# Second attention layer: value projection by quads of heads, partly moved ahead, and plain float32 products

## What was changed

It acts on layer 1. The values of four heads (a quad) are made by one group of six matmuls of 512 columns with weights cut per quad (`v4`), where before a pair of heads took six of 256 columns. Those of the past tile are made for all 16 heads in the gap, where fills stood, but for two matmuls; those of the own tile in the first four head steps. They are kept whole in plain float32. Queries and keys are kept in plain float32 too, and are made two heads off. Scores are one plain float32 matmul in place of three float32r ones, and the context is two in place of four. DVE makes both halves of the context, and its low halves of values and probabilities and two of the three steps on queries and keys are gone. The weight ring has ten places for eight, and eight of them first hold the value weights.

```diff
-RING, STAGING, LANDINGS = 8, 4608, 10
+RING, STAGING, LANDINGS = 10, 4608, 10
...
+def late_steps():
+    return [([("qk", j + 2)] if j + 2 < H else []) + ([("wo", j // 2)] if j % 2 else []) for j in range(1, H)]
...
+ALL_V = [("v4", n) for n in range(DC * QUADS)]
+BESIDE_RING = ("qk", 2)
+LATE_STEPS = late_steps()
+RING_ORDER = ALL_V + [("qk", 0), ("qk", 1)] + [piece for step in LATE_STEPS for piece in step]
+assert len(ALL_V) + 2 == RING
...
+        for n, piece in enumerate(RING_ORDER[:RING]):
+            plan.setdefault(("moe", 0, 14 + 2 * n // 5), []).append(("att", L, *piece))
+        plan["gap", 0, 0] = [("att", L, *BESIDE_RING)]
+        for n, step in enumerate(LATE_STEPS):
+            if step:
+                plan["att", L, n - 1] = [("att", L, *piece) for piece in step]
...
+        def quad_bank(q, t): return bank[6 if t == 0 and q % 2 else 5]
+        def quad(t, q): return (V_past, V_own)[t][:, 4 * HD * q:4 * HD * q + 4 * HD]
...
                         less(0, qkn).then_inc(qk_ready, 1)
                     else:
-                        q_rest = wrote(less(0, P))
-                        less(P, S)
-                        dve.wait_ge(dve_step, q_rest)
-                        v.tensor_tensor(QKl[:, a:a + P], qk_bank(g)[:, qkn:qkn + P],
-                                        QKl[:, a:a + P].bitcast(F32), ALU.add).then_inc(qk_ready, 1)
+                        v.tensor_tensor(QK32[:, a:a + P], qk_bank(g)[:, qkn:qkn + P], QK32[:, a:a + P], ALU.add)\
+                            .then_inc(qk_ready, 1)
...
+                    if L == 1:
+                        dve.wait_ge(ctx_done, g + 1)
+                        link(v.tensor_scalar(Ch[:, a:a + P], ctx_bank[:, 0:P], 1.0, None, ALU.mult))
+                        v.tensor_tensor(Cl[:, a:a + P], ctx_bank[:, 0:P], Ch[:, a:a + P].bitcast(F32), ALU.subtract)\
+                            .then_inc(ctx_ready, 1)
+                        return
...
+                    qk_low(0)
+                    qk_low(1)
+                    masked_scores(0)
+                    normalise(0)
+                    qk_low(2)
+                    masked_scores(1)
+                    normalise(1)
+                    qk_low(3)
+                    context_low(0)
+                    for j in range(2, H + 1):
+                        if j < H:
+                            masked_scores(j)
+                        context_low(j - 1)
+                        if j < H:
+                            normalise(j)
+                        if j + 2 < H:
+                            qk_low(j + 2)
+                        if j == 3:
+                            residual(OWN)
+                    return
...
+                    qk_high(0)
+                    v_quad(3, 0)
+                    v_quad(0, OWN)
+                    round_weights("att", L, -1)
+                    qk_high(1)
+                    exponentials(0)
+                    qk_high(2)
+                    exponentials(1)
+                    qk_high(3)
+                    for j in range(1, H + 1):
+                        probsT_high(j - 1)
+                        if 2 <= j < H:
+                            exponentials(j)
+                        if 2 <= j < H - 2:
+                            qk_high(j + 2)
+                        if j < QUADS:
+                            v_quad(j, OWN)
+                        if j == 1:
+                            round_weights("att", L, 0)
+                        round_weights("att", L, j)
+                    return
...
+            def values(q, t, these=range(3 * DC)):
+                low = wait_hT_high(3, t)
+                parts = [weights("att", 1, "v4", DC * q + c) for c in range(DC)]
+                pe.wait_ge(v_hi, quad_made(q, t) - (q == 0 if t else q > 0))
+                for n in these:
+                    kind, c = divmod(n, DC)
+                    if kind == 2:
+                        pe.wait_ge(*low)
+                    token, half = ((0, 1), (0, 0), (1, 0))[kind]
+                    last = nc.tensor.matmul(quad_bank(q, t)[:, :], hT(c, P * t, P)[token], parts[c][half],
+                                            start=n == 0, stop=n == 3 * DC - 1, skip_group_check=True)
+                if 3 * DC - 1 in these:
+                    last.then_inc(v_done, 1)
...
+                    if L == 1:
+                        pe.wait_ge(qk_ready, g + 1)
+                        after(pe, probs_ready, g - 1)
+                        a = 512 * (g % 2)
+                        nc.tensor.matmul(score_bank(g)[:, P:P + S], QK32[:, a:a + P], QK32[:, a + P:a + P + S],
+                                         start=True, stop=True).then_inc(scores_done, 1)
+                        return
...
+                    if L == 1:
+                        q, a = divmod(j, 4)
+                        pe.wait_ge(v_hi, quad_made(q, OWN) + 1)
+                        for t in range(TILES):
+                            last = nc.tensor.matmul(ctx_bank[:, 0:P], quad(t, q)[:, HD * a:HD * a + HD],
+                                                    PT32[:, S * (g % 2) + P * t:S * (g % 2) + P * t + P],
+                                                    start=t == 0, stop=t == TILES - 1)
+                        last.then_inc(ctx_done, 1)
+                        return
...
+                    project_qk(0)
+                    values(QUADS - 1, 0, range(2 * DC, 3 * DC))
+                    values(0, OWN)
+                    project_qk(1)
+                    scores(0)
+                    project_qk(2)
+                    scores(1)
+                    project_qk(3)
+                    transpose_probs(0)
+                    values(1, OWN)
+                    context(0)
+                    for j in range(2, H):
+                        transpose_probs(j - 1)
+                        scores(j)
+                        if j == 2:
+                            project_out(0)
+                        context(j - 1)
+                        if j + 2 < H:
+                            project_qk(j + 2)
+                        if j < QUADS:
+                            values(j, OWN)
+                        project_out(j - 1)
+                    keep_warm(2, bank[2])
+                    transpose_probs(H - 1)
+                    keep_warm(2, bank[2])
+                    context(H - 1)
+                    keep_warm(3, bank[2])
+                    project_out(H - 1)
+                    return
...
                     keep_warm(3, bank[4])
                     transpose_z(3, 0)
-                    keep_warm(4, bank[4])
-                    gla_turn(1)
-                    keep_warm(2, bank[4])
+                    keep_warm(3, bank[7])
+                    values(0, 0, range(0, 2))
+                    gla_turn(1, (0,))
+                    values(0, 0, range(2, 4))
+                    values(1, 0, range(0, 2))
+                    gla_turn(1, (1,))
+                    values(1, 0, range(2, 4))
                     gla_output(1)
-                    project_v(1, 0, 0, wait_hT_high(3, 0))
-                    keep_warm(3, bank[1])
-                    project_v(1, 1, 0)
+                    values(0, 0, range(4, 6))
+                    values(1, 0, range(4, 6))
+                    values(2, 0, range(0, 4))
                     transpose_z(3, 1)
-                    keep_warm(4, bank[1])
+                    values(2, 0, range(4, 6))
+                    values(3, 0, range(0, 4))
```

More of the change, by code:

```diff
@@ L126, in weight_schedule @@
     for L in range(2):
-        at = {piece: ("att", L, n - 3) for n, step in enumerate(ATT_STEPS) for piece in step}
-        for n, piece in enumerate(ATT_ORDER):
-            if L == 0:
+        if L == 0:
+            at = {piece: ("att", L, n - 3) for n, step in enumerate(ATT_STEPS) for piece in step}
+            for n, piece in enumerate(ATT_ORDER):
                 where = ("start", 0, n) if n < START else at[piece]
-            else:
-                where = ("moe", 0, 14 + n // 2) if n < RING else at[piece]
-            plan.setdefault(where, []).append(("att", L, *piece))
+                plan.setdefault(where, []).append(("att", L, *piece))
+            continue
+        for n, piece in enumerate(RING_ORDER[:RING]):
[4 more added lines that the diff above has]
+                plan["att", L, n - 1] = [("att", L, *piece) for piece in step]
     early = moe_pieces(0, " ".join(f"{g}g {g}u {g}d" for g in FIRST_GROUPS))
@@ L144, in weight_schedule @@
     return plan
-PARTS = ("start", 0), ("att", 0), ("moe", 0), ("att", 1), ("moe", 1)
+PARTS = ("start", 0), ("att", 0), ("moe", 0), ("gap", 0), ("att", 1), ("moe", 1)
 SCHEDULE = weight_schedule()
@@ L153 @@
                | {p for p in ORDER if p[:2] == ("moe", 0) and p[2] in FIRST_GROUPS}
-               | {p for w in SCHEDULE if w[:2] == ("att", 1) for p in SCHEDULE[w] if p[2] in ("wv", "wo")})
+               | {p for w in SCHEDULE if w[:2] == ("att", 1) for p in SCHEDULE[w] if p[2] == "wo"})
```

(124 more changed lines are left out.)

26 lines of the change are left out of this document (11 added, 15 removed).

## What the kernel has to compute

```python
x = L0_attn_x                                        # (4, 256, 256)
x = x + 0.5 * ffn(layernorm(x), ...)                 # layer L = 0
x = x + gla(layernorm(x), W_qkv, W_out)              # linear attention with cumulative sums
x = x + 0.5 * ffn(layernorm(x), ...)                 # layer L = 1, the same weights

def ffn(x, ...):                                     # H = 16 heads of HD = 128, D = 256
    h = rmsnorm(x, ln1_w)
    q, k, v = (h @ w for w in (wq, wk, wv))          # (256, 16, 128) each
    attn = softmax(where(causal, q @ k.T / sqrt(128), -1e9))
    x = x + (attn @ v) @ wo
    h = rmsnorm(x, ln2_w)
    return x + routed_experts(h, top 6 of 16) + shared_expert(h)
```

## The kernel as it stood

| | before |
|---|---|
| time, median of 3 runs | 260.36 us (260.13 to 260.57) |
| the profiled execution | 261.61 us, its span on the slowest core 259.8 us |
| PE busy | 248.6 us (96%) |
| DVE busy | 188.6 us (73%) |
| ACT busy | 157.5 us (61%) |
| POOL busy | 173.0 us (67%) |
| DMA | 32.29 MB, mean 124 GB/s |

### Profiler output for the unedited kernel

The page is one execution under the profiler, slowest core; times in us unless marked ns, Lnnn a source line. Parts: engine busy times, 40 slices in busy tenths (PEclk is TensorE's granted clock), DMA queues, the critical chain, the costliest instruction groups (busy, mean ns, idle before and its releaser), DMA issues.

```text
span 259.8 us, 5510 instructions; the slowest of 8 cores (257.5 to 259.8 us)
## 1 busy us (share of the span) xinstructions
PE 248.6 (96%) x1837; PEld 229.7 (88%) x1837; DVE 188.6 (73%) x657; ACT 157.5 (61%) x404; POOL 173.0 (67%) x150
## 2 busy tenths in 40 slices
PE   8699999999998999999999999889999999999995
PEld 2498999999997699999999975579999999599994
DVE  2478878787887577555488978778988888566553
ACT  2459778786856469765546724246677776374551
POOL 2649899999976068999714853123999995078550
PEclk9999999999999999999999999999999999999999
DMA  6955558666354214678732450001545345105000
GB/s 142 286 171 143 162 150 241 180 187 165 118 148 150 69 51 143 203 192 248 221 82 81 104 142 1 3 0 44 160 154 150 103 131 194 45 16 167 3 0 20
DMA packets 15723, 32.29 MB, mean 124 GB/s; under 512 B 1744, under 2 KB 2384, under 8 KB 15696
## 3 DMA queue, kind: packets, MB, share of 16 engines
q1 hardware_dynamic: 15552, 31.74, 42.0%
q10 hardware_dynamic: 144, 0.20, 0.2%
HBM read 31.80 MB, written 0.13 MB: 123 GB/s over the span
## 4 chain that ended last, share of the span: by engine, by line
PE 66%; DVE 21%; ACT 7%; DMA 3%; issue 2%; POOL 0%; SPq 0%; DVEq 0%; ACTq 0%
PE bank L1145 43%; PE bank L1309 5%; ACT bank L584 4%; PE bank L1265 4%; DMA raw<-att_dram 3%; DVE QK L801 3%; DVE work L836 3%; PE bank L1373 3%; PE bank L1185 3%; DVE bank L819 2%; PE bank L1276 2%; DVE Vl L790 2%; DVE Cl L854 2%; PE bank L1162 2%; PE bank L1396 1%
## 5 line engine op out<-in xcount | busy, mean ns | idle before, releaser
L459 POOL TENSOR_TENSOR ring_l<-raw,ring_h 128x512 fp32r<-128x512 f32 (+1 forms) x82 | 114.9, 1416 | 34.7 <-ACT ring_h L558 32.9
L558 ACT ACTIVATE ring_h<-raw 128x512 fp32r<-128x512 f32 (+1 forms) x67 | 45.4, 694 | 7.2 <-DMA raw<-att_dram 6.8
L1145 PE MATMUL bank<-ring_h,hT 128*128 128x256 f32 (+1 forms) x200 | 36.0, 301 | 0.0
L584 ACT ACTIVATE bank<-bank,nmax 128x256 f32<-128x256 f32 (+1 forms) x48 | 19.7, 411 | 25.5 <-DVE nmax L819 25.5
L911 DVE SCALAR_TENSOR_TENSOR work<-work,bank 128x192 f32<-128x192 f32 (+2 forms) x54 | 15.7, 332 | 23.4 <-ACT work L638 23.4
L1145 PEld LDWEIGHTS bank<-ring_h,hT 128*128 128x128 f32 x200 | 30.2, 189 | 0.1
L459 POOL TENSOR_TENSOR kept_l<-raw,kept_h 128x768 fp32r<-128x768 f32 (+3 forms) x18 | 29.6, 1656 | 0.8
L1145 PE MATMUL bank<-kept_h,hT 128*128 128x384 f32 (+3 forms) x144 | 28.2, 317 | 0.0
L1145 PE MATMUL bank<-hT,ring_h 128*128 128x256 f32 x188 | 27.5, 282 | 0.0
L1265 PE MATMUL bank<-QK 128*128 128x128 f32 (+1 forms) x144 | 24.9, 298 | 0.2 <-DVE QK L809 0.2
L1145 PEld LDWEIGHTS bank<-hT,ring_h 128*128 128x128 f32 x188 | 24.6, 190 | 0.0
(11 more groups left out here) (163 smaller groups left out, 596.4 us busy)
## 6 DMA issues: line engine op xcount, KB each, us to landing
raw<-att_dram SPq DMA_DIRECT2D x68, 256.0 KB, 3.1
raw<-gu_dram SPq DMA_DIRECT2D x18, 384.0 KB, 3.7
raw<-dn_dram SPq DMA_DIRECT2D x10, 384.0 KB, 3.3
raw<-gu_dram SPq DMA_DIRECT2D x4, 256.0 KB, 3.5
raw<-dn_dram SPq DMA_DIRECT2D x2, 256.0 KB, 4.1
raw<-gu_dram SPq DMA_DIRECT2D x1, 368.0 KB, 4.3
raw<-gu_dram SPq DMA_DIRECT2D x1, 352.0 KB, 5.0
front<-front_dram ACTq DMA_DIRECT2D x1, 194.0 KB, 3.2
```

Source lines behind the costliest of these rows:

```text
L459: nc.gpsimd.tensor_tensor(lo, raw_place(n), hi.bitcast(F32), ALU.subtract)\
L558: nc.scalar.activation(place(piece)[0], raw_place(n), ACT.Copy).then_inc(act_rounded, 1)
L584: last = nc.scalar.activation(score_bank(g)[:, a:b], score_bank(g)[:, a:b], ACT.Exp, bias=nmax[:, q:q + 1], scale=-1.0, accum_out=rsum[:, ...
L1145: last = nc.tensor.matmul(o, a, b, start=start and n == 0, stop=stop and n == len(hi + lo) - 1, skip_group_check=not (start and stop))
```

## Timing with the edit

Change in run time: +1.9%.

The kernel after takes 265.29 us (median of 4 runs, 265.13 to 265.33) against 260.3 us before: 4.99 us slower, a ratio of 1.019 with a 95% interval of 1.0172 to 1.0207. The profiled execution after took 265.27 us, its spans lie between 262.0 and 263.4 us (median of the cores 262.7 us, before 258.0 us), and the granted clock is at least 0.998 on every core, as before. In the runs of the experiments some cores show a granted clock near 0.98 in many executions of every kernel, before's too, so spans, stretches and steps are read there on cores at a clock of 1.00.

What follows compares the result with a forecast made beforehand. PE's matmuls and an equally long loop through masking, exponentials and normalisation bound later heads at 2.75 us. Gains of 6.5, 0.3 and 0.5 us less 3 us lost gave 3.5 to 4.5 us faster: 256.5 us, range 253.5 to 259.8.

Steps and rivals of the forecast that it cites:

- 2.75 us a head: Layer 1's attention, heads 4 to 15: each head takes 2.75 us after the change, gaining 12 x 0.54 = 6.5 us.
- TensorE's sum: PE's work per later head: scores 0.44, context 0.44, queries and keys 1.0, transposes 0.44, output 0.35; 2.6 to 2.7 us.
- The base of the later heads: Kernel before, layer 1's attention: 3.29 us a head, applied to heads 4 to 15 for a gain of 6.5 us.
- The front: First steps of layer 1's attention: own values cost 5.1 us of matmuls, more queries and keys; 3 us lost.
- 0.6 us of waiting for weights: First steps of layer 1's attention: about 0.6 us of waiting because value weights still hold the ring.
- The gap: Ahead of layer 1's attention: value matmuls replace equal fills, one low half less before the last norm; 0.3 us gained, at most 1.
- The last head: End of layer 1's attention: the last head gives some 0.5 us of gain.
- The way to the other side: Plain float32 matmuls whose weights load in several steps add about 0.6 us to every head, bringing 262 us; slower overall 0.10.
- DVE left the chain: Layer 1's attention: DVE's own work falls to about 1.9 us a head, so it stops being the bound.

## Review

### Why the prediction was wrong

It forecast 256.5 us, 3.8 us faster, and the kernel became 5 us slower.

**What made the kernel slower.** The change put the own tile's values, 5.6 us of matmuls (four groups of 1.40 us), into the opening of layer 1's attention and its first three head steps, which grew by 4.8 us (2.32 + 2.44; a head step goes from one head's context, probabilities by values, to the next head's). The later steps, freed of values and of VectorE's low halves, were to pay for it, and did not: the next eight take 3.26 us each, against 3.29 before. Both halves are shown. With two thirds of the own values left out the attention took 57.6 us in place of 60.9. With ScalarE's rounding of weights moved ahead of its copy of queries and keys, and nothing else changed, each of the eight steps fell from 3.26 to 2.94 us and the attention took 58.35 us. With the copies of the first steps reordered as well it took 57.2 us, as good as the 57.0 us before, and no better.

**The step that failed: 2.75 us a head.** The prediction summed TensorE's work (2.6 to 2.7 us) and one loop, from the scores through masking, exponentials and normalisation to the transposes (1.85 us and PE's part), and took the longer. There is a second loop, that it never walked: TensorE ends the queries and keys two heads on, ScalarE copies them (0.49 us), rounds a weight piece (0.62 us) and only then copies the turned probabilities (0.38 us), for which the context waits (0.47 us), behind which stand the next queries and keys (1.26 us). With overlaps and hops this is 3.26 us. ScalarE has only 58% of busy time there (5.76 of 10 us), and the forecast gave it no term but the exponentials; its order, not its load, sets the time. With the rounding out of the way the steps still took 2.94 us, and not 2.75. There TensorE waits some 0.2 us from the end of the scores until ScalarE has copied the turned probabilities; that share is read from the trace, no run isolates it.

**TensorE's sum was right by luck.** From start to start its work in such a step is context 0.47, queries and keys 1.26, output 0.36, transposes 0.22 and scores 0.43, in all 2.74 us. The forecast had about 1.0 for queries and keys and 0.44 for the transposes, and the two errors cancel.

**The base of the later heads was too high.** The forecast took 3.29 us for each of twelve steps of the kernel before and counted 6.5 us of gain. In the first eight of the twelve 0.8 us came, 0.5 of it because one of them had been 3.82 us long. In the last four none came (12.05 us against 11.83). Before, the last two of these took only 2.67 and 2.58 us; now they take 2.92 and 3.24. The output projection now follows directly on the context of the same head, no queries and keys are left to stand between them, and PE waits for VectorE's two halves of the context (read from the trace; no run changed that order):

```profile
222.38 0.35 PE L1424 MATMUL bank<-ring_l,Ch 128*128 128x256 f32 x1 [0.80 <-DVE Cl L917]
...
225.30 0.36 PE L1424 MATMUL bank<-ring_l,Ch 128*128 128x256 f32 x1 [0.80 <-DVE Cl L917]
```

**The front was under-sized.** 3 us of loss were forecast for the opening and the first steps, and 4.8 came. The work of 24 matmuls was sized about right (0.235 us each, 0.21 forecast: 5.6 us in place of 5.1), and no 0.6 us of waiting for weights is seen there. ScalarE's order took part once more: the copy of a group's values (0.60 us) and the rounding (0.62 us) stood ahead of the probabilities' copy, and moving them behind it took 1.0 us from the two steps between context 1 and context 3 and 0.3 us from the one before. The rest is not split up.

**The gap**, the stretch of the linear attention ahead of layer 1's attention, was forecast 0.3 us shorter and is 0.55 us longer. The low half that was taken out ahead of its last norm was not what the norm waited for: it waits for GpSimd's scales in both traces, 15.6 us after the start of the gap in both (core 5, before, then after):

```profile
164.70 0.41 DVE L768 TENSOR_SCALAR Z<-front,mv,scales 128x256 f32<-128x256 f32 x1 [0.45 <-POOL scales L482]
```

```profile
165.96 0.41 DVE L835 TENSOR_SCALAR Z<-front,mv,scales 128x256 f32<-128x256 f32 x1 [1.02 <-POOL scales L518]
```

Behind the norm's transposes six value matmuls (1.40 us) stand where four fills (0.86 us) were. They are longer than the wait they fill, for ScalarE's copy of the transposes, and the attention starts 1.67 us after these (166.43 to 168.10) where it had been 1.16 us. That is read from the traces; no run changed the gap. **The last head** was forecast to gain 0.5 us and gained 0.26.

**The way to the other side was not the one named.** The forecast said that a plain float32 matmul whose weights load in several steps might add 0.6 us to a head. It does stand in the trace as two matmuls with two weight loads, but costs about what the sum had (0.44 us each): 0.43 us for the scores, 0.47 us for the context. Replacing the plain float32 scores by one float32r matmul, a third of a microsecond less of TensorE in each head, left the eight steps at 3.26 us. That price was luck too, for its base was wrong: a transpose was taken as 0.22 us of plain float32, from a row of the chain that has 0.45 us for two. From start to start, two transposes of the kernel after take 0.22 us together (200.76 to 200.98).

**What held:** DVE left the chain of the steps that make queries and keys, as forecast, and its work there is 1.92 us a head, for which 1.9 was forecast.

### What to carry to other kernels

When the binding engine is relieved, walk the order of every other engine for one period, the half-idle ones too, and ask for each of its waits what stands behind it in the queue. Here ScalarE, at 58%, cost 2.6 us because it rounded a weight piece behind a wait of 1.15 us and not during it, ahead of a copy that the matmuls needed. In these traces ScalarE took its instructions in the order of the program, so work that can be done at any time (rounding a weight piece) belonged in front of the wait and not between the wait and a consumer's copy. Matmuls moved together into the front cost nearly their full length, and matmuls of about that length in waits of later steps were free: 3.8 us cost 3.3, and 3.5 cost none. And take the gain of a period only for those periods that have its length: the last two steps before were 0.6 to 0.7 us shorter than the one that was read.

### What the runs showed of the hardware

A plain float32 matmul of 128 or 256 columns stands in the trace as two matmuls with two weight loads. It took 0.43 us for 256 columns, where a float32r one of 256 columns took 0.12 us. Two products of 128 columns took 0.47 us, where the four float32r matmuls of the context before took 0.46 us. Two float32 transposes of 128 columns took 0.22 us together, 0.11 us each, and so are not priced like them. ScalarE's copy of 512 columns from PSUM took 0.60 us and of 256 columns 0.38 us, and the rounding at 200.99 begins 0.10 us before the copy ahead of it ends. The Trainium skill, "ScalarE: Activation LUTs", section "What ACT_TABLE_LOAD costs", has 186 ns and 0.833 ns for each column for an activation with immediate scale and bias, an estimated 0.61 and 0.40 us, and that back-to-back ones overlap by some 93 ns. The trace agrees with all three.
